# Reordering the pair loop: values ahead of linear scores, key copy ahead of exponentials, one pair of transposes split by bank, weight folding ahead of value sums

## The edit

The change reorders work on TensorE, ScalarE and VectorE in the pair loop. No product, exponential or copy is added or removed. In parts:

1. **Values first.** In steps 1 and 2 of rounds 1 to 3 TensorE runs `linear_values(u - 1)` and `soft_values(u - 1)` before `linear_scores(q, j)`. In step 1 the eight transposes of `turn_attention` to banks 5 and 6 go behind the values and before the linear scores. ScalarE makes both copies to `pts` (`weights_out(u, 0)` and `weights_out(u, 1)`) inside `project_out(q, 2)`, ahead of `even_queries(2)` and the last two exponents; before, one copy stood between `even_queries` and the exponents, and the other behind them.
2. **z2 by bank.** In step 3 (and once behind the loop) `turn_residual` first turns all three tiles' lower half into bank 7, then waits for the copy out of bank 6, then turns the upper halves into bank 6. It stands between `linear_values` and `soft_values`. Before, all six transposes waited for bank 6 and stood ahead of both.
3. **Keys ahead of exponentials.** In step 5 of rounds 0 to 2 ScalarE runs `keys_out` of pair q+1, with its wait for the projection, before the six exponentials of its unit, no longer behind them.
4. **Folding ahead of sums.** `fold` moves from step 1 of round 0 to step 0, ahead of `sum_values`, its last product goes to bank 2, and the copies of its results move with it on ScalarE and VectorE. ScalarE's copy of the first value row (`first_row_out`, L880 before) moves ahead of the exponentials in round 0.

The diff, cut to its core:

```diff
...
     a, b = banks
     act.wait_ge(S["pj_mm"], 6 * p + 2 * project_place(p, k) + 2)
     if k == 0:
-        keys_out(0, b, slice(0, 128))
+        if p == 0:
+            keys_out(0, b, slice(0, 128))
         even_queries(p, 0, a, slice(0, 128))
     elif k == 1:
         exponents(p, 0, a, slice(0, 128))
         exponents(p, 1, b, slice(0, 128))
     else:
         keys_out(2, b, slice(0, DR))
+        between()
         even_queries(p, 2, a, slice(0, DR))
-        between()
         exponents(p, 2, a, slice(DR, 128))
         exponents(p, 3, b, slice(DR, 128))

...
-        act.activation(zX[:, c, :], PS[:, 6 + c, 0:PT], ACT.Identity, bias=col("lnm_b", c), scale=col("lnm_g", c)
+        act.activation(zX[:, c, :], PS[:, 7 - c, 0:PT], ACT.Identity, bias=col("lnm_b", c), scale=col("lnm_g", c)
                        ).then_inc(S["z2_out"], 1)

 def gelu(p):
...
     act.wait_ge(S["c_x3T"], p + 1)
     act.activation(X[:, :, PT * p:PT * p + PT], PS[:, 6:8, 0:PT], ACT.Copy).then_inc(S["c_x3s"], 1)

+def fold_out():
+    act.wait_ge(S["fold_mm"], 2)
+    act.activation(w_po[:, 0, :], PS[:, 5, 0:D], ACT.Copy).then_inc(S["fold_a"], 1)
+    act.activation(w_po[DR:128, 2, :], PS[DR:128, 6, 0:D], ACT.Copy).then_inc(S["fold_a"], 1)
+
+def first_row_out(q):
+    act.wait_ge(S["su_mm"], q + 1)
+    act.activation(first_rows(q, VI, CH), PS[CH:CH + 1, 7, 0:2 * D].rearrange("p (s h e) -> p s h e", s=2, e=DH), ACT.Copy
+                   ).then_inc(S["vi_row"], 1)
+
 def tanh(n):
     act.wait_ge(S["e_up"], n + 1)
     act.activation(product(0, n), PS[:, 5, :], ACT.Tanh, scale=0.5).then_inc(S["e_sg"], 1)
...
     if u >= 1 and u <= UNITS * PAIRS:
         if j != 1:
             weights_out(u - 1, 0)
-        weights_out(u - 1, 1)
+            weights_out(u - 1, 1)
     if j == 4 and q >= 1:
         act.activation(carrier_a[:, 2 * p + 1:2 * p + 2], minus_half[:, 0:1], ACT.Exp)
-    if j == 1 and q == 0:
-        act.wait_ge(S["fold_mm"], 2)
-        act.activation(w_po[:, 0, :], PS[:, 5, 0:D], ACT.Copy).then_inc(S["fold_a"], 1)
-        act.activation(w_po[DR:128, 2, :], PS[DR:128, 6, 0:D], ACT.Copy).then_inc(S["fold_a"], 1)
-    elif j == 1:
+    if j == 1 and q >= 1:
         attention_out(p)
     elif j == 2 and q >= 1:
         linear_turned(p)
+    if j == 5 and q + 1 < PAIRS:
+        act.wait_ge(S["pj_mm"], 6 * (q + 1) + 2 * project_place(q + 1, 0) + 2)
+        keys_out(0, 6, slice(0, 128))
+    if j == 0 and q == 0:
+        fold_out()
+        first_row_out(q)
     if q < PAIRS:
         weights(u, 0)
         weights(u, 1)
-    if j == 0 and q < PAIRS:
-        act.wait_ge(S["su_mm"], q + 1)
-        act.activation(first_rows(q, VI, CH), PS[CH:CH + 1, 7, 0:2 * D].rearrange("p (s h e) -> p s h e", s=2, e=DH), ACT.Copy
-                       ).then_inc(S["vi_row"], 1)
+    if j == 0 and 0 < q < PAIRS:
+        first_row_out(q)
     elif j == 4 and q + 1 < PAIRS:
         project_out(q + 1, 1, (5, 6))
     elif j == 5 and q + 1 < PAIRS:
...
     if j == 0 and q == 0:
         images_out(1, 3, (3, 4))
     if j == 0 and q < PAIRS:
-        project_out(q, 2, (5, 6), lambda: weights_out(u, 0))
+        project_out(q, 2, (5, 6), lambda: (weights_out(u, 0), weights_out(u, 1)))
     elif j == 1 and q + 1 == PAIRS:
         tanh(0)
     if q == 0:
...
                        ).then_inc(S["max_out"], 1)
     if q + 1 == PAIRS and j in (4, 5):
         gated(LAST[j])
+    if j == 0 and q == 0:
+        dve.wait_ge(S["fold_mm"], 3)
+        dve.tensor_copy(const[:, :], PS[:, 2, 0:D]).then_inc(S["fold_v"], 1)
     if j == 0 and q < PAIRS:
         dve.wait_ge(S["su_mm"], q + 1)
         for kind, bank in ((VA, 7), (VT, 6)):
             v = first_rows(q, kind, 0)
             dve.tensor_tensor(v, PS[0:1, bank, 0:2 * D].rearrange("p (s h e) -> p s h e", s=2, e=DH), v, ALU.add
                               ).then_inc(S["v_row"], 1)
-    elif j == 1 and q == 0:
-        dve.wait_ge(S["fold_mm"], 3)
-        dve.tensor_copy(const[:, :], PS[:, 7, 0:D]).then_inc(S["fold_v"], 1)
     elif j == 3:
         if q >= 1:
             normalised(in_res, in_z, p, "c_rs2", "c_z2")
...
         mm = turn_split(PS[:, 6, 128 * t:128 * t + 128], PS[:, 7, 128 * t:128 * t + 128], src(t))
     mm.then_inc(S[done], 1)

+def turn_residual(p, banks_read=None):
+    for t in range(TP):
+        pe.wait_ge(S["c_z2"], p * TP + t + 1)
+        pe.transpose(PS[:, 7, 128 * t:128 * t + 128], z[:, t, 0:DM], ident[:, :])
+    if banks_read is not None:
+        banks_read()
+    for t in range(TP):
+        mm = pe.transpose(PS[:, 6, 128 * t:128 * t + 128], z[:, t, DR:D], ident[:, :])
+    mm.then_inc(S["z2_mm"], 1)
+
 def in_z(t):
     return z[:, t, :]

...
 def fold():

     pe.wait_ge(S["set_b"], 2)
+    pe.wait_ge(S["q_even"], 1)
+    pe.wait_ge(S["q_odd"], 1)
+    pe.wait_ge(S["k_out"], 1)
+    pe.wait_ge(S["v_out"], 1)
     for n, (bank, lo, k) in enumerate(((5, 0, slice(0, 128)), (6, DR, slice(128, D)))):
         pe.matmul(PS[lo:128, bank, 0:D], w_pt[:, 0, k], w_out[:, 0, :], start=True, stop=False, skip_group_check=True)
         pe.matmul(PS[lo:128, bank, 0:D], w_pt[DR:128, 1, k], w_out[DR:128, 2, :], start=False, stop=True,
                   skip_group_check=True).then_inc(S["fold_mm"], 1)
-    pe.matmul(PS[:, 7, 0:D], const_all[:, 0, :], w_out[:, 0, :], start=True, stop=False, skip_group_check=True)
-    pe.matmul(PS[:, 7, 0:D], const_all[DR:128, 1, :], w_out[DR:128, 2, :], start=False, stop=False, skip_group_check=True)
-    pe.matmul(PS[:, 7, 0:D], ones[:, 0:128], row("out_b"), start=False, stop=True, skip_group_check=True
+    pe.matmul(PS[:, 2, 0:D], const_all[:, 0, :], w_out[:, 0, :], start=True, stop=False, skip_group_check=True)
+    pe.matmul(PS[:, 2, 0:D], const_all[DR:128, 1, :], w_out[DR:128, 2, :], start=False, stop=False, skip_group_check=True)
+    pe.matmul(PS[:, 2, 0:D], ones[:, 0:128], row("out_b"), start=False, stop=True, skip_group_check=True
               ).then_inc(S["fold_mm"], 1)
+
+def projected(q, bank):
+    pe.wait_ge(S["q_even"], 2 * q + 2)
+    pe.wait_ge(S["q_odd"], 2 * q + 2)
+    pe.wait_ge(S["k_out"], 2 * q + 2)
+    pe.wait_ge(S["phi_r"], 4 * q + bank - 2)
+    pe.wait_ge(S["phi_e"], 4 * q + bank - 2)

 def first_filler(q, j):
     p = q - 1
     if j == 0 and q < PAIRS:
         if q == 0:
-            pe.wait_ge(S["k_out"], 1)
+            fold()
         else:
             if q == 1:
                 pe.wait_ge(S["fold_v"], 1)
...
                 pe.wait_ge(S["c_x3s"], q - 1)
         sum_values(q)
     elif j == 1:
-        def free(bank):
-            if bank < 7:
-                pe.wait_ge(S["q_even"], 2 * q + 2)
-                pe.wait_ge(S["q_odd"], 2 * q + 2)
-                pe.wait_ge(S["k_out"], 2 * q + 2)
-                pe.wait_ge(S["phi_r"], 4 * q + bank - 2)
-                pe.wait_ge(S["phi_e"], 4 * q + bank - 2)
-
-        if q == 0:
-            free(6)
-            fold()
-        else:
-            turn_attention(p, (5, 6), free).then_inc(S["aT_mm"], 1)
+        if q >= 1:
+            turn_attention(p, (5, 6), lambda bank: projected(q, bank)).then_inc(S["aT_mm"], 1)
     elif j == 2 and q >= 1:
         if q + 1 < PAIRS:
             pe.wait_ge(S["v_out"], 4 * q + 6)
...
     if j == 0 and q == 0:
         turn_images(1, 3, (3, 4))
     if j == 3 and q >= 1:
-        if q + 1 < PAIRS:
-            pe.wait_ge(S["v_out"], 4 * q + 7)
-        turn_tiles(in_z, "c_z2", p, "z2_mm")
+        turn_residual(p, (lambda: pe.wait_ge(S["v_out"], 4 * q + 7)) if q + 1 < PAIRS else None)

 def third_filler(q, j):
     p = q - 1
     if j == 0 and q < PAIRS:
         pe.wait_ge(S["q_even"], 2 * q + 1)
         pe.wait_ge(S["q_odd"], 2 * q + 1)
+
+        if q == 0:
+            pe.wait_ge(S["fold_a"], 2)

         def sums_read():
             pe.wait_ge(S["v_row"], 2 * q + 2)
...
             state_out(p)
         if q + 1 < PAIRS:
             if q == 0:
-                pe.wait_ge(S["fold_a"], 2)
+                projected(q, 5)
             else:
                 pe.wait_ge(S["so_read"], 2 * p + 1)
-            project_values(q + 1, 0, (5, 6), (lambda: pe.wait_ge(S["so_read"], 2 * p + 2)) if q >= 1 else None)
+            project_values(q + 1, 0, (5, 6), (lambda: pe.wait_ge(S["so_read"], 2 * p + 2)) if q >= 1 else (lambda: projected(q, 6)))
         else:
             pe.wait_ge(S["so_read"], 2 * p + 2)
             pe.wait_ge(ld_moe, 16 * (3 + 2 * E_S))
...
     elif q >= 1:
         pe.wait_ge(S["ab_read"], TURN["o", 3 * q - 1] + 1)
         turn_attention(q - 1, (7,))
+    values_first = j in (1, 2) and q >= 1
+    if turning and values_first:
+        linear_values(u - 1)
+        soft_values(u - 1)
+    if j == 1:
+        first_filler(q, j)
     if q < PAIRS:
         pe.wait_ge(S["ab_read"], TURN["l", q, j])
         if j in (0, 4):
             pe.wait_ge(S["phi"], 4 * q + 2 + j // 2)
         linear_scores(q, j)
-    if j == 1:
-        first_filler(q, j)
-    second_filler(q, j)
-    if turning:
```

(15 more changed lines are left out.)

## The computation

```python
xn = _ln(x, ln1_g, ln1_b)
scores = where(mask, -10000.0, q @ k.T * scale)          # soft attention, window of 64, causal
attn = softmax(scores, axis=-1)
ao = (attn @ v) @ attn_proj_w + attn_proj_b
q2 = (elu(q2) + 1.0001) * scale; k2 = elu(k2) + 1.0001   # linear attention, causal
so = cumulative_num(q2, k2, v2) / (cumulative_den(q2, k2) + 0.0001)
so = _ln(so @ ssm_out_w + ssm_out_b, ssm_ln_g, ssm_ln_b)
x2 = x + (ao + so) @ out_w + out_b
h = gelu(_ln(x2, lnm_g, lnm_b) @ mlp_w1 + mlp_b1)
out = x2 + (h @ mlp_w2 + mlp_b2)
```

## Where the time went without the edit

| | us |
|---|---|
| median of 3 runs | 767.1 (767.02 to 771.89) |
| the profiled execution | 766.63 |
| its span, first to last instruction | 765.1 |
| PE busy in the span | 731.7 (96%) |
| PEld (weight loads) busy | 521.1 (68%) |
| DVE, ACT, POOL busy | 300.7, 239.2, 213.8 |

### Its profile

How to read it: one execution, slowest core, us unless ns; L and a number is a source line. 1 busy time by engine, 2 the same in 40 slices (tenths; PEclk the granted TensorE clock), 3 DMA queues, 4 the chain that set the end, 5 groups by cost and what they waited for, 6 DMA issues and landing times.

```text
span 765.1 us, 17114 instructions
## 1 busy us (share of the span) xinstructions
PE 731.7 (96%) x6954; PEld 521.1 (68%) x6954; DVE 300.7 (39%) x804; ACT 239.2 (31%) x515; POOL 213.8 (28%) x284
## 2 busy tenths in 40 slices
PE   8999898999998899899999999999999999999996
PEld 7447565666676666657646664588889789888554
DVE  1346566566546726545232662211212211211234
ACT  0213343455546464553333201112122221122110
POOL 5536114653223221310010045211111111111263
PEclk9999999999999999999999999999999999999998
DMA  8600001800000000000000017189999999995132
GB/s 315 253 0 2 3 1 70 283 3 2 2 1 3 2 2 2 3 2 2 1 0 1 1 49 292 47 353 366 355 372 344 363 357 356 337 361 195 32 88 82
DMA packets 33485, 101.38 MB, mean 133 GB/s; under 512 B 4873, under 2 KB 19726, under 8 KB 28048
## 3 DMA queue, kind: packets, MB, share of 16 engines
q1 hardware_dynamic: 23472, 68.92, 24.9%
q0 software_dynamic: 9952, 31.60, 11.0%
HBM read 90.66 MB, written 9.83 MB: 131 GB/s over the span
## 4 chain that ended last, share of the span: by engine, by line
PE 85%; DVE 9%; issue 2%; ACT 1%; DMA 1%; POOL 0%; SPq 0%; DVEq 0%; ACTq 0%
PE PS L1575 14%; PE PS L2349 9%; PE PS L2214 8%; PE PS L2228 6%; PE PS L2353 5%; PE PS L2216 4%; PE PS L2365 3%; PE PS L2317 2%; PE PS L1581 2%; DVE sm L1319 2%; PE PS L1587 2%; PE PS L2370 2%; PE PS L1657 1%; PE PS L1999 1%; PE PS L2005 1%
## 5 line engine op out<-in xcount | busy, mean ns | idle before, releaser
L1533 DVE TENSOR_TENSOR rh<-rsg,PS 128x768 f32<-128x768 f32 x32 | 30.5, 955 | 158.4 <-ACT rsg L985 158.4
L2349 PE MATMUL PS<-xt,w_rgu 128*128 128x128 f32 x576 | 70.1, 276 | 1.0 <-ACT rsg L985 1.0
L2349 PEld LDWEIGHTS PS<-xt,w_rgu 128*128 128x128 f32 x576 | 67.5, 192 | 3.1 <-issue 3.1
L985 ACT ACTIVATE rsg<-PS 128x768 f32<-128x768 f32 x32 | 26.0, 812 | 132.5 <-PE PS L2353 101.7
L2214 PE MATMUL PS<-X,w_sgu 128*128 128x512 f32 x132 | 64.3, 609 | 0.1
L661 POOL DMA_DIRECT2D y_slots<-ys x32 | 17.6, 551 | 156.4 <-ACT ys L977 156.4
L815 ACT ACTIVATE pb<-sm,nm 128x128 f32<-128x128 f32 x144 | 42.4, 374 | 27.9 <-DVE nm L1323 27.8
L1575 PE MATMUL PS<-w_rdn,rh 128*128 128x192 f32 x288 | 50.9, 327 | 0.0
L1575 PEld LDWEIGHTS PS<-w_rdn,rh 128*128 128x128 f32 x288 | 46.2, 190 | 0.4 <-issue 0.4
L563 POOL TENSOR_TENSOR rs<-ve,minus_half 128x3 f32<-128x3 f32 x12 | 10.4, 871 | 123.8 <-DVE ve L1246 123.8
L2214 PEld LDWEIGHTS PS<-X,w_sgu 128*128 128x128 f32 x132 | 22.8, 190 | 30.9 <-issue 28.4
(11 more groups left out here) (390 smaller groups left out, 1477.6 us busy)
## 6 DMA issues: line engine op xcount, KB each, us to landing
w_rgu<-in_wgu SPq DMA_DIRECT2D x24, 1152.0 KB, 8.4
w_pgu<-in_wgu SPq DMA_DIRECT2D x16, 1152.0 KB, 7.8
w_rdn<-in_wd POOLq DMA_DIRECT2D x22, 576.0 KB, 7.1
w_pdn<-in_wd POOLq DMA_DIRECT2D x16, 576.0 KB, 6.5
x_slots<-zeros SPq DMA_DIRECT2D x1, 3072.0 KB, 20.1
xs<-x_slots SPq DMA_DIRECT2D x32, 96.0 KB, 4.7
y_slots<-ys POOLq DMA_DIRECT2D x32, 96.0 KB, 5.8
w_sgu<-in_shared_gu SPq DMA_DIRECT2D x2, 1152.0 KB
```

The costliest lines, as they stand in the source:

```text
L985: act.activation(rsg[:, j, :], PS[:, 0:2, :].rearrange("p a b -> p (a b)")[:, 0:FF], ACT.Silu).then_inc(S["r_sg"], 1)
L1533: dve.tensor_tensor(rh[:, j, :], rsg[:, j, :], PS[:, 2:4, :].rearrange("p a b -> p (a b)")[:, 0:FF], ALU.mult).then_inc(S["r_h"], 1)
L2349: pe.matmul(dst(y, m), w[:, y, 128 * m:128 * m + 128], xt[:, j, y, :], start=(m % 4 == 0), stop=False, skip_group_check=True)
```

## A guess before measuring

The prediction took TensorE's work plus the waits between to bound the kernel. Its terms, 2.0 + 1.4 + 1.6 + 2.7 - 0.9 = 6.8 us, gave 760.3 us for the median, range 757.8 to 764.0.

## Timing with the edit

The edit saved 1.2% of the run time.

| | us |
|---|---|
| median of 4 runs, kernel before | 769.5 (767.02 to 773.47) |
| median of 4 runs, changed kernel | 760.4 (760.24 to 762.45) |
| ratio | 0.9878, 95% interval 0.9844 to 0.9912 |
| forecast | 760.3, range 757.8 to 764.0 |

The kernel is faster by 1.2%, and the forecast time was met to 0.1 us. The profiled execution of the changed kernel took 762.45 us with a span of 760.8; the other three had spans of 758.7 to 758.9. This one is longer mainly because TensorE's granted clock fell once in it (first experiment). That 769.5 to 760.4 is more than the 6.8 us of the sum also goes with the clock, as the last part on the prediction tells.

What follows compares the result with a forecast made beforehand.

Steps and rivals of the forecast that it cites:

- the sum: All terms together: 2.0 + 1.4 + 1.6 + 2.7 - 0.9 = 6.8 us gained, 760.3 for the median.
- What bounds the loop: Pair loop: TensorE's work plus the waits between set the time; a wait taken out moves all that follows forward.
- Fold: Round 0, steps 0 and 1: moving the fold removes waits of 1.13, 0.17, 0.97 and 0.42; 2.7 us, bounds 1.1 and 3.1.
- the numbers in brackets: Wait lengths read from the profile before, used as fold gains in round 0: 1.13, 0.17, 0.97 and 0.42 us.
- Values first, step 1: Step 1, rounds 1 to 3: values fill a wait of 1.25; 0.68 us a round, 2.0 in three.
- Values first, step 2: Step 2, rounds 1 to 3: values fill the linear scores' wait; 0.47, 0.47 and about 0.45, 1.4 us together.
- z2: Step 3: earlier last transpose lets `widen` start earlier; 0.75 in rounds 1 and 2, 0.1 in round 3, 1.6 us together.
- Keys: Step 5: early key copy gives 0 in rounds 1 and 2, as `lin` comes last; round 0 loses 0.9 us.
- The gain given back: Rival: filled waits return as new waits in steps 1 and 3 and the fold; gain 3.8, so 763.3 us; chance 0.14.
- both places with little room: Where new waits might arise: 0.1 us to spare for the exponent in step 1, and ScalarE's queue in step 3.
- The clock rival: Rival: TensorE's clock falls to half in step 1, costing 10.6 us for one step, so 770.9; chance 0.04.
- the one per cent on which my chances turned: Whole kernel: 7.7 us, about what a measurement can tell from no change; faster 0.29, same 0.67, slower 0.04.

Runs made afterwards that it cites:

- first experiment: The changed kernel run again with no edit, for a base and a second profile; 760.52 us, ratio 0.9874 to the kernel before.
- keys_back: Changed kernel with ScalarE's key copy put back behind the exponentials in all rounds; 759.98 us, ratio 0.9869 to the kernel before.
- keys_back_r0: Changed kernel with ScalarE's key copy put back behind the exponentials in round 0 alone; 759.51 us, ratio 0.9863 to the kernel before.
- queries_split: Changed kernel with, in step 5, ScalarE's even queries ahead of the exponentials and VectorE's odd queries behind `lin`; 758.38 us, ratio 0.9851.
- copies_back: Changed kernel with ScalarE's two copies to `pts` in steps 0 and 1 back in their old places, values still first; 766.49 us, ratio 0.9965.
- step2_only: Changed kernel with values first in step 2 only; early copies kept, step 1's transposes still ahead of linear scores; 763.39 us, ratio 0.9923.
- fold_back_filled: fold_back with seven matmuls that compute nothing in the wait ahead of the fold; 767.15 us, ratio 0.9964 to the kernel before.
- fold_back: Changed kernel with part 4 undone: fold in step 1 of round 0, ScalarE's row copy behind the exponentials; 769.26 us, ratio 0.9992.
- z2_old_place: Changed kernel with z2 still turned by bank but put back ahead of the linear values; 762.94 us, ratio 0.9910 to the kernel before.

## Review

### Why the prediction was right

**What bounds the loop: right.** Most of the idle time taken out came back as time. TensorE's idle time in round 2 fell by 2.17 us and the round by 1.76; part of the idle time turned into longer groups, such as the state projection below. By parts the loop gave 3.11 (fold), 1.52 and 1.50 (steps 1 and 2), 1.47 (z2) and -0.95 (keys), 6.65 in all against 6.8. That the sum is so near is in part luck: the fold was sized 0.4 too small and step 1 0.5 too large.

**Fold: 2.7 forecast, 3.11 measured; a mis-sized term.** The waits went as said:

```profile
126.47 0.59 PE L2050 MATMUL PS<-w_out,w_pt 128*128 128x192 f32 x2
...
133.03 0.81 PE L1819 MATMUL PS<-X,w_qk 128*128 128x384 f32 x2
133.68 0.81 PE L1822 MATMUL PS<-X,w_qk 128*128 128x384 f32 x2
134.41 0.59 PE L1825 MATMUL PS<-X,w_qk 64*128 64x384 f32 x1
```

And in the kernel before, the first of these projections:

```profile
128.80 0.81 PE L1808 MATMUL PS<-X,w_qk 128*128 128x384 f32 x2
...
131.40 0.59 PE L1814 MATMUL PS<-X,w_qk 64*128 64x384 f32 x1
```

My sum took the numbers in brackets for the price of the waits. From the start of the first projection to that of the second it was 1.78 us before (128.80 to 130.58) and is now 0.65 (133.03 to 133.68): 1.13 saved by a wait written as 0.97, and the second is 0.09 shorter too (0.82 to the next start before, 0.73 now). The same walk over the other waits gives 1.20 for the 1.13, 0.24 for the 0.17 and 0.50 for the 0.42. That is 3.16 in all, against 2.69 by the brackets.

**Values first, step 1: 0.68 forecast, 0.51 measured, three times; a mis-sized term.** The walk was right to 0.05 us up to the state projection: the wait for `pts` is 0.35 (forecast 0.3) and the exponents come in time. The miss is behind it. TensorE's values and state projection, ScalarE's third attention copy, and TensorE's weight loads that wait for it, in round 2:

```profile
241.79 0.32 PE L1938 MATMUL PS<-lin,va 128*32 128x64 f32 x8 [0.35 <-issue]
...
245.02 1.49 PE L1981 MATMUL PS<-w_so,aoX 128*128 128x192 f32 x6
```

```profile
245.38 0.48 ACT L832 ACTIVATE mix<-PS 64x384 f32<-64x384 f32 x1
```

```profile
245.02 0.68 PEld L1981 LDWEIGHTS PS<-w_so,aoX 128*128 128x128 f32 x4 [0.21 <-ACT aoX L830]
245.91 0.30 PEld L1981 LDWEIGHTS PS<-w_so,aoX 128*128 128x128 f32 x2 [0.21 <-ACT mix L832]
```

The group lasts 1.49 us in place of 1.24: 0.25 for the third tile, which I had put at 0.1. It shows in no list of TensorE's waits, only in the group's length and on the weight loads.

**Values first, step 2: 0.47, 0.47, 0.45 forecast, 0.54, 0.53, 0.43 measured.** In step 2 the linear scores wait no more, and the sizes of rounds 1 and 2 are again the bracket (0.47) and a little.

**z2: 0.75, 0.75, 0.1 forecast, 0.67, 0.67, 0.13 measured.** In round 2 ScalarE and, behind it, `widen`:

```profile
264.98 1.23 ACT L842 ACTIVATE zX<-PS,cols 128x384 f32<-128x384 f32 x2 [0.18 <-PE PS L2008]
```

```profile
265.80 0.88 PE L2020 MATMUL PS<-zX,w_m 128*128 128x384 f32 x2
```

`widen` starts 0.82 behind ScalarE's start, where I took half of 1.24 and a little, 0.7: that is the 0.1. Undoing the part gave the same numbers back.

**Keys: 0 in rounds 1 and 2 and a loss of 0.9 forecast, 0 and 0.95 measured,** and shown by keys_back, keys_back_r0 and queries_split. The rows at the end of round 0, with the first scores of round 1:

```profile
166.80 0.58 ACT L772 ACTIVATE km<-PS,cols 128x384 f32<-128x384 f32 x1 [1.71 <-PE PS L1827]
167.28 1.75 ACT L816 ACTIVATE pb<-sm,nm 128x128 f32<-128x128 f32 x6
168.93 0.66 ACT L768 ACTIVATE qm<-PS,q_be,parity 128x384 f32<-128x384 f32 x1
...
169.69 0.56 PE L1865 MATMUL PS<-km,qm 32*64 32x128 f32 x12 [0.89 <-issue]
```

**The rivals.** The gain given back did not happen: both places with little room held. copies_back and step2_only show what late copies and late exponents cost in step 1; no run made ScalarE late in step 3. The weight loads are busy for 42.77 of 61.74 us, 69%, and the filled waits still did not return. The Trainium skill (Perfetto Trace Analysis, Identifying the Most-Contended Engine) would have TensorE's headroom judged by the arithmetic done as a share of the peak and by that share of the weight loads. The trace doesn't bear that out for the second: TensorE's idle time, 4.04 us of the round, was the better guide to what filling waits could give. The clock rival did not happen: no profile of the changed kernel has a clock below 1.00 in the loop. But a fall was priced too high for one place (10.6; those measured cost 1.5 to 4.7) and underrated as a part of both kernels' times.

**The part the sum left out.** The sum, 6.8, was set against 767.1. That was the level without falls: the 69 executions of the kernel before that were timed with the experiments have a median of 768.81, and ten of the changed kernel 760.45, 8.4 apart; those near the lowest (15 up to 767.5, 8 up to 761.0) have medians of 767.05 and 760.40, 6.65 apart. So some 1.7 us of the difference goes with the clock falling less often. Of the 69, none lies between 767.41 and 768.12, and 20 lie between 768.4 and 768.85, about 1.6 above 767.05: that is the price of one short fall, by the 1.66 of the token stage and the 1.46 of fold_back_filled. Where in the kernel before these falls lie is not known, as its one profile has none. That the forecast met the median to 0.1 us is luck in this part: it rests on the first three runs having had their median at the level without falls. By that level the change is worth 0.9%; the measured 1.2% lies beyond the one per cent on which my chances turned, and I had put only 0.29 on that.

### What to carry to other kernels

Filling a wait of the bounding engine pays only if the work of the other engines that it needs is moved with it: here TensorE's new order in step 1 loses 0.9 us a round if ScalarE's copies don't move with it. Walk each filled wait with the durations of its own step, down to the last operand of the next long group, and price it by the distance between starts with the wait less that without it, which was 0.07 to 0.25 us more than the bracket here. Before moving an operation forward, ask which of all that the next step waits for comes last; moving any other gives nothing, as the keys did while `lin` came last, and can cost something, as they did in round 0.

### What the runs showed of the hardware

TensorE's granted clock can fall to 0.50 (1.2 GHz) in the midst of a kernel that keeps it 96% busy. The profiles here show six falls outside the kernel's end: five short ones of some 3 us, which cost 1.5 to 1.7 each (in the token stage ten instructions of 1.89 us took 3.55), and one of some 10 us in fold_back, which cost 4.66. Five of them came behind a wait of 1.2 us or more: 0.2 us behind the end of the wait of 1.40 in fold_back, and after TensorE had been at work again for 1.6 to 2.7 us in step2_only (twice, waits of 1.54 and 1.55), z2_old_place (1.22) and fold_back_filled (1.21).

Such a wait is not enough, though. The same wait of 1.54 in round 2 of step2_only brought no fall, nor did the wait of 1.22 in round 3 of the changed kernel or those of 1.24 to 1.25 of the kernel before, and copies_back waited 1.75 us in step 1 of three rounds with the clock at 1.00 all through its loop. Nor is it needed: the token stage's fall came with TensorE fully busy, on 16x64 matmuls. What decides stays open. The clock of step2_only around the first of its falls, where the wait ended at 179.34:

```profile
178.00:180.00 2.00, 0.66 (x6) 0.64 (x7) 1.81 (x4) 1.64 (x4) 0.57 (x2) 1.00 0.00 0
180.00:182.00 2.00, 2.00 (x61) 1.76 (x61) 0.67 (x1) 1.50 (x3) 1.84 (x3) 0.82 0.00 0
182.00:183.00 1.00, 1.00 (x31) 1.00 (x22) 0.29 (x1) 0.97 (x4) 1.00 (x2) 0.50 0.00 0
```
